# Reordering the first norm and the last layer's gate rows in a four-layer adaLN kernel

**Profile.** One profiled execution on the slowest core, in us unless ns is written; L12 is line 12 of the kernel. 1 busy time (PEld: TensorE's weight loads), 2 busy tenths in 40 slices (PEclk: granted clock), 3 DMA queues, 4 the chain that ended last, 5 costly groups with the idle time before them and its releaser, 6 DMA issues.

```text
span 4151.6 us, 77967 instructions
## 1 busy us (share of the span) xinstructions
PE 3767.8 (91%) x25067; PEld 2529.9 (61%) x25067; DVE 3238.5 (78%) x11883; ACT 2228.8 (54%) x6889; POOL 1281.9 (31%) x1084
## 2 busy tenths in 40 slices
PE   6999999999999998989989978989978999899735
PEld 5777777777777776666654434335555666555533
DVE  6888888888888886667769986777886778788561
ACT  4877777778777774226764433332223222577401
POOL 1333333333333331014537865540000000222007
PEclk9999999999999998998999999999977999899757
DMA  2000000000000001211000000000000000000203
GB/s 121 2 1 2 1 2 1 2 1 2 2 2 2 2 1 51 88 55 62 2 2 0 0 10 1 1 0 1 1 1 32 1 1 1 31 2 2 62 9 52
DMA packets 30835, 63.57 MB, mean 15 GB/s; under 512 B 3424, under 2 KB 19808, under 8 KB 29152
## 3 DMA queue, kind: packets, MB, share of 16 engines
q1 hardware_dynamic: 24288, 52.29, 3.6%
q0 software_dynamic: 6144, 6.30, 0.9%
HBM read 49.93 MB, written 8.65 MB: 14 GB/s over the span
## 4 chain that ended last, share of the span: by engine, by line
PE 71%; DVE 15%; issue 7%; ACT 5%; POOL 2%; DMA 1%; DVEq 0%; POOLq 0%; ACTq 0%; SPq 0%
PE ps L462 9%; PE ps L501 9%; PE ps L170 8%; PE ps L443 6%; PE ps L486 5%; PE ps L1573 3%; PE ps L1544 3%; PE ps L1542 3%; DVE gbbc L2189 2%; PE ps L2137 2%; PE ps L2150 2%; PE ps L919 2%; DVE gbbc L2178 2%; DVE gbbc L2184 2%; PE ps L897 2%
## 5 line engine op out<-in xcount | busy, mean ns | idle before, releaser
L587 DVE CUSTOM_DVE_ANT_0 T<-ps,C 128x128 f32<-128x128 f32 x2048 | 451.4, 286 | 1.9
L734 POOL TENSOR_TENSOR W<-W,T 128x512 f32<-128x512 f32 x256 | 260.7, 1039 | 525.3 <-DVE T L623 525.3
L681 ACT ACTIVATE W<-T 128x128 f32<-128x128 f32 x1024 | 396.0, 391 | 46.0 <-DVE T L608 46.0
L734 POOL TENSOR_TENSOR T<-T 128x512 f32<-128x512 f32 x256 | 260.8, 1039 | 484.9 <-DVE T L623 484.9
L462 PE MATMUL ps<-T 64*128 64x128 f32 (+1 forms) x4096 | 405.5, 338 | 4.3 <-DVE T L587 4.3
L462 PEld LDWEIGHTS ps<-T 64*128 64x128 f32 x4096 | 344.6, 187 | 85.6 <-issue 64.5
L681 ACT ACTIVATE T<-T 128x128 f32<-128x128 f32 x1024 | 396.2, 391 | 0.0
L501 PE MATMUL ps<-W,gbbc 128*64 128x256 f32 x3072 | 388.1, 388 | 3.1 <-ACT T L698 3.1
L598 DVE COPY_PREDICATED W<-gbbc,ps 128x512 f32<-128x512 int32 x512 | 342.7, 721 | 38.0 <-PE ps L170 38.0
L170 PE MATMUL ps<-C,T 128*128 128x128 f32 (+1 forms) x1617 | 264.1, 301 | 63.4 <-DVE T L294 33.5
L170 PEld LDWEIGHTS ps<-C,T 128*128 128x128 f32 (+1 forms) x1617 | 196.0, 149 | 141.1 <-issue 45.5
(11 more groups left out here) (403 smaller groups left out, 8801.2 us busy)
## 6 DMA issues: line engine op xcount, KB each, us to landing
T<-crow_dram SPq DMA_DIRECT2D x128, 128.0 KB, 3.0
W<-in_l1f_dram SPq DMA_DIRECT2D x1, 6152.0 KB, 18.3
W<-in_l0a_dram SPq DMA_DIRECT2D x1, 5172.5 KB, 24.7
W<-in_l2f_dram SPq DMA_DIRECT2D x1, 3160.0 KB, 11.2
W<-in_l3f_dram SPq DMA_DIRECT2D x1, 3076.0 KB, 10.9
W<-in_sm_dram SPq DMA_DIRECT2D x1, 2729.0 KB, 10.3
W<-in_l0f_dram SPq DMA_DIRECT2D x1, 2256.0 KB, 29.4
X<-in_x_dram SPq DMA_DIRECT2D x1, 2048.0 KB, 12.9
```

The source lines that it names most:

```text
L587: done(e.tensor_tensor_reduce(sm[:, at:at + 128], src, m, 1.0, -3.0e38, ALU.add, ALU.max, mx[:, col:col + 1]), s["masked"], x == (3 if ban ...
L681: done(e.activation(a.Pr[i % 4][:, at:at + w_], a.Sm[i % 2][:, at:at + w_], ACT.Exp, bias=a.ngs[i % 4][:, c:c + 1], scale=a.scale, accum_o ...
L734: e.tensor_tensor(pr, pr, a.rins[i % 4][:, c:c + 4].unsqueeze(2).broadcast_to([P, 4, 128]), ALU.mult).then_inc(s["norm"].sem, 1)
```

**Starting point.**

| what | value |
|---|---|
| time, median of three runs | 4152.79 us (4151.6 to 4167.44) |
| the profiled execution's own time | 4153.31 us |
| its span | 4151.6 us |
| TensorE busy | 91% of the span |
| VectorE busy | 78% |
| ScalarE busy | 54% |
| chain that ended last: TensorE, VectorE, ScalarE | 71%, 15%, 5% |
| x, from issue at 1.72 us to landing | 12.9 us |
| one late count round in the last layer | 2.37 us, of which TensorE waits 1.77 us for VectorE |
| four transposes between two counts | 1.09 us |
| granted TensorE clock, 3890 to 3912 us, 3918 to 3935 us, 3935 to 3990 us | 0.50, 0.65, 0.50 |

**Reference program.**

```python
x = L0_attn_x
mod = (_silu(L0_c) @ L0_wmod).reshape(16, 6, 1, -1)        # likewise in each layer
sa, ca, ga, sb, cb, gb = (mod[:, n] for n in range(6))
ga = (2 * (ga >= 0) - 1) * jnp.maximum(jnp.abs(ga), 0.25)  # gb likewise
h = _layernorm(x) * (1 + ca) + sa
x = x + ga * attention(h)
h = _layernorm(x) * (1 + cb) + sb
x = x + gb * feed_forward(h)
...
# feed_forward of the last layer: each of 8 experts takes the 512 rows with the highest scores
scores = (x_flat @ Wg.T).T
top_vals, token_idx = jax.lax.top_k(scores, 512)
token_w = softmax(top_vals)
xg = x_flat[token_idx]
y = ((silu(xg @ W1.T) * (xg @ W3.T)) @ W2.T) * token_w
out = zeros.at[token_idx].add(y)
```

**Modification.** The load of x is issued first, then the modulation's parameters, then the constants. VectorE takes the statistics of ten tiles ahead of its modulation steps and of 22 tiles after them. ScalarE instead of VectorE copies the four PSUM banks of the modulation; VectorE's last steps on the columns come after the first eight normalized tiles. In the last layer the gate rows stand between counts 9 to 12, in other banks, the transposes between counts 1 to 8, and ScalarE takes the exponential before its copies.

```diff
+def modulation_out_act(k, e, ls):
+    for l in ls:
+        e.wait_ge(*k.s_mmm(l + 1))
+        k.ca.then(e.activation(k.modT[:, 96 * l:96 * l + 96], k.bank[l][:, 0:96], ACT.Copy, bias=0.0, scale=1.0))
...
 def modulation_dve(k, m, e):
...
-    for l in range(4):
-        e.wait_ge(*k.s_mmm(l + 1))
-        c.then(e.tensor_copy(k.modT[:, 96 * l:96 * l + 96], k.bank[l][:, 0:96]))
+def modulation_last_dve(k, m, e):
+    c = k.cd
+    e.wait_ge(k.dsem["const"], 16)
+
+    e.wait_ge(k.ca.sem, 4)
...
-def layernorm_dve(k, n, e, *ends):
+def layernorm_dve(k, n, e, between=None):
...
+        if i == 7 and between is not None:
+            between()
...
-def layernorm_act(k, n, e):
+def layernorm_act(k, n, e, between=None):
     e.wait_ge(*k.s_var(n.th + 1))
     e.activation(n.v1, n.v1, ACT.Sqrt, bias=0.0, scale=1.0).then_inc(k.s_std.sem, 1)
+    if between is not None:
+        between()
...
 def pick_pe(k, f, e):
...
-    e.wait_ge(*k.s_rows(4 * f.gate.no + 4))
+    e.wait_ge(*s["asked"](1))
+    transpose(k, e, banks[0][0:8, 0:128], f.mx).then_inc(s["answered"].sem, 1)
+    e.wait_ge(*s["asked"](2))
+    e.matmul(banks[1][:, 0:8], k.C["ones"][0:8, :], f.top[0:8, :], start=True, stop=True).then_inc(s["answered"].sem, 1)
     e.matmul(k.bank[7][:, 0:128], k.C["ones"], k.C["tri"], start=True, stop=True)
     e.matmul(k.bank[7][:, 128:256], k.C["tri"], k.C["ones"], start=True, stop=True).then_inc(s["numbers"].sem, 1)
-    pick_back(k, f, e, 0)
-    e.wait_ge(*s["asked"](1))
-    transpose(k, e, banks[0][0:8, 0:128], f.mx).then_inc(s["answered"].sem, 1)
-    pick_back(k, f, e, 1)
-    e.wait_ge(*s["asked"](2))
-    e.matmul(banks[1][:, 0:8], k.C["ones"][0:8, :], f.top[0:8, :], start=True, stop=True).then_inc(s["answered"].sem, 1)
-    pick_back(k, f, e, 2)
-    pick_back(k, f, e, 3)
     for n in range(COUNTS):
         e.wait_ge(*s["asked"](n + 3))
         e.matmul(banks[n % 2][:, 0:8], k.C["ones"], f.c8, start=True, stop=True).then_inc(s["answered"].sem, 1)
-        if 1 <= n <= 4:
-            pick_back(k, f, e, 3 + n)
+        if 1 <= n <= 8:
+            pick_back(k, f, e, n - 1)
+        elif 9 <= n <= 12:
+            if n == 9:
+                e.wait_ge(*s["taken"](8))
+            gate_rows_pe(k, f.gate, e, (n - 9,), (k.bank[4], k.bank[3]))
...
         @block.sync
         def _(e):
+            e.dma_start(k.X[:, :], dram["x"][:, :]).then_inc(k.dsem["x"], 16)
+            load(k, e, "mods", k.T)
             load(k, e, "const", k.C_tile)
-            load(k, e, "mods", k.T)
-            e.dma_start(k.X[:, :], dram["x"][:, :]).then_inc(k.dsem["x"], 16)
...
         def _(e):
+            e.wait_ge(*d["x"])
+            for i in range(10):
+                stats(k, e, i)
             modulation_dve(k, mod, e)
-            e.wait_ge(*d["x"])
-            for i in range(NT):
+            for i in range(10, NT):
                 stats(k, e, i)
-            layernorm_dve(k, ln[0], e, k.s_mod(1))
+            layernorm_dve(k, ln[0], e, lambda: modulation_last_dve(k, mod, e))
...
             layernorm_pe(k, ln[7], e, logits_pe(k, f4, e))
-            gate_rows_pe(k, g3, e)
             pick_pe(k, f4, e)
...
         def _(e):
             modulation_act(k, mod, e)
-            layernorm_act(k, ln[0], e)
+            modulation_out_act(k, e, range(3))
+
+            def modulated():
+                modulation_out_act(k, e, (3,))
+                e.wait_ge(k.dsem["const"], 16)
+                e.wait_ge(*k.s_mod(1))
+
+            layernorm_act(k, ln[0], e, modulated)
```

More of the change, by code:

```diff
@@ L193, in modulation_plan @@
     return m
+def modulation_out_act(k, e, ls):
+    for l in ls:
+        e.wait_ge(*k.s_mmm(l + 1))
+        k.ca.then(e.activation(k.modT[:, 96 * l:96 * l + 96], k.bank[l][:, 0:96], ACT.Copy, bias=0.0, scale=1.0))
 def modulation_act(k, m, e):
-    e.wait_ge(k.dsem["const"], 16)
     e.wait_ge(k.dsem["mods"], 16)
@@ L248, in gate_rows_plan, with gate_rows_pe @@
     return g
-def gate_rows_pe(k, g, e):
-    for h in range(4):
+def gate_rows_pe(k, g, e, hs, banks):
+    for h in hs:
         past(e, k.s_rows, 4 * g.no + h - 1)
@@ L256, in gate_rows_pe, with gate_rows_act @@
             b = 4 * h + j
-            done(e.matmul(k.bank[7 - h % 2][:, 128 * j:128 * j + 128], g.col[:, b:b + 1].broadcast_to([P, 128]),
+            done(e.matmul(banks[h % 2][:, 128 * j:128 * j + 128], g.col[:, b:b + 1].broadcast_to([P, 128]),
                           k.C["ident"], start=True, stop=True), k.s_row, j == 3)
-def gate_rows_act(k, g, e):
+def gate_rows_act(k, g, e, banks):
     for h in range(4):
         e.wait_ge(*k.s_row(4 * g.no + h + 1))
-        e.activation(k.gbbc[:, 512 * h:512 * h + 512], k.bank[7 - h % 2][:, :], ACT.Copy).then_inc(k.s_rows.sem, 1)
+        e.activation(k.gbbc[:, 512 * h:512 * h + 512], banks[h % 2][:, :], ACT.Copy).then_inc(k.s_rows.sem, 1)
 def layernorm_plan(k, l, sub, no, region, th=None):
@@ L280, in layernorm_plan @@
     return n
-def layernorm_dve(k, n, e, *ends):
+def layernorm_dve(k, n, e, between=None):
     e.wait_ge(*k.s_aggr(32 * (n.no + 1)))
-    for s, v in ends:
-        e.wait_ge(s, v)
     e.tensor_scalar(n.v1, n.var, 1e-5, None, ALU.add).then_inc(k.s_var.sem, 1)
@@ L1412, in fold_act @@
     gate_groups_act(k, f, e)
-    gate_rows_act(k, f.gate, e)
+    gate_rows_act(k, f.gate, e, (k.bank[7], k.bank[6]))
     for u in range(72 + FOLD_LAG):
@@ L1817, in back @@
                      scale=1.0).then_inc(s["taken"].sem, 1)
+    e.wait_ge(*s["shifted"](1))
+    e.activation(f.E0, f.E0, ACT.Exp, bias=0.0, scale=1.0).then_inc(s["gexp"].sem, 1)
     number = k.bank[7][:, 0:128]
@@ L1824, in pick_act @@
     e.activation(f.own, k.bank[7][:, 128:129], ACT.Copy, bias=0.0, scale=1.0).then_inc(s["numbered"].sem, 1)
-    for g in range(2):
+    for g in range(8):
         back(g)
[L1827 to L1830, removed]
+    gate_rows_act(k, f.gate, e, (k.bank[4], k.bank[3]))
     for x in range(8):
@@ L2871, in _ @@
             layernorm_pe(k, ln[1], e, logits_pe(k, f0, e))
-            gate_rows_pe(k, g0, e)
+            gate_rows_pe(k, g0, e, range(4), (k.bank[7], k.bank[6]))
             fold_pe(k, f0, e)
@@ L2879, in _ @@
             layernorm_pe(k, ln[5], e, logits_pe(k, f3, e))
-            gate_rows_pe(k, g2, e)
+            gate_rows_pe(k, g2, e, range(4), (k.bank[7], k.bank[6]))
             moe_pe(k, f3, e)
```

**Forecast.** Two short stretches where TensorE does not set the pace, the first norm and last layer's routing, hold everything after them. Gains of 11.9 and 4.2 us, together 16.1, plus 1 us for the clock, gave 4136 us (4128 to 4145).

**Effect.** About level: a run takes 0.36% less time than it did.

The kernel after the change takes 4139.03 us, the median of 12 runs, against 4154.13 us for the kernel before in its own 12 runs: a ratio of 0.9964, with an interval of 0.995 to 0.9978, that is 15 us less. The forecast was 4136 us (4128 to 4145). The profiled execution took 4136.18 us with a span of 4134.4 us, 17.2 us less than the span before.

What follows compares the result with a forecast made beforehand.

Steps and rivals of the forecast that it cites:

- the first HT tile 11.9 us earlier: First norm: with statistics under the modulation's matmuls, the first HT tile starts at about 28.5 instead of 40.45 us.
- the statistics leave the serial chain: First norm: ten pairs of statistics fit before the modulation's matmuls, 22 need 8.7 us under them, ending near 24.1 us.
- the modulation's matmuls start at 15.4 us: First norm: parameters land some 2.3 us later behind x, so the matmuls run from about 15.4 to 25.8 us.
- the root at the end of the statistics: First norm: statistics end near 24.1 us, root and eight rows near 27.1, then column work takes 1.4 us.
- returns 6.5 us: Last layer: VectorE's request waits from 3912.74 to 3919.24 us; moving the gate rows away returns 6.5 us.
- 0.7 for the slower clock: Last layer: the answers and the first counts may run at TensorE's slower clock, costing 0.7 us.
- 1.6 for four longer count rounds: Last layer: eight row passes may take 2.2 us against 1.77 us left, so four rounds grow 0.4 us each.
- net 4.2: Last layer: gain of 4.2 us left from 6.5 us after the costs of 0.7 and 1.6 us.
- 1 us for a smaller idle gap ahead of the attention: Before the attention: a smaller idle gap may bring TensorE's higher clock a little sooner, gaining 1 us.
- The feared way to the other side: First attention: denser start keeps TensorE's clock low, losing over 40 us, about 4176 us; chance of slower 0.03.

**Why the prediction was right, and which of its steps were not.**

**The main cause.** The forecast of 4136 us (4128 to 4145) covers the measured 4139.03 us. The kernel became 15 us faster chiefly because the first attention starts 12 us earlier: its first matmul at 36.57 instead of 48.55 us. With the part at the first norm alone the time fell by 13.0 us (4140.04 against 4153.07 us, ratio 0.9969, 0.9946 to 0.9992), and with it alone the last layer's routing, from the copy of the scores to the finished row numbers, took 124.9 us as before (125.05). The prediction had the first HT tile 11.9 us earlier; it came 11.5 us earlier (28.98 against 40.45 us), and ScalarE then wrote all of HT in 7.5 instead of 8.1 us. It is not a higher clock of TensorE over the launch: the mean granted clock was 0.937 before and 0.936 after.

**Why the first norm is shorter.** The step said that the statistics leave the serial chain and run under the modulation's matmuls. Two runs confirm that it is mainly this overlap and not the early x by itself. With x loaded last and all statistics behind VectorE's modulation steps the first attention still starts at 39.23 us; with x loaded first but all statistics ahead of those steps it starts only at 44.05 us. What ScalarE's copies of the banks and the later column steps bring was not measured apart; both runs have them.

**A right number by wrong steps.** The prediction had the modulation's matmuls start at 15.4 us because the parameters land later; they started at 15.32 us, but held by something else. The parameters' first use was at 12.64 us, where the prediction had them land near 12.0, VectorE's part was done at 14.46 us (14.03 + 0.43), and the matmuls then waited for the constants, which land last now, at 15.27 us. The prediction also missed that removing ScalarE's first wait, the one for the constants, takes a table load out of the chain: 1.28 us before at 9.77 us, behind the parameters, and after at 0.80 us, when ScalarE has nothing else to do. The other way, it had the root at the end of the statistics; they end at 23.15 us, about 1 us earlier than forecast, but ScalarE copies a bank, loads the root's table for 1.28 us and takes the root only at 24.78 us. "ScalarE: Activation LUTs" of the Trainium skill, section "What ACT_TABLE_LOAD costs", gives about 1283 ns for such a load; the trace agrees with 1.28 us at each of the three places. The section adds about 1380 ns of drain to every switch; here the trace differs, the next activation starts 0.01 us after the load ends. These errors nearly cancelled: HT starts at 28.98 us, forecast 28.5. That the number came so close is luck. The load of the kernel before, then four lines of the kernel after:

```profile
9.77 1.28 ACT L200 ACT_TABLE_LOAD   x1 [9.77 <-DMA T<-in_mods_dram]
```

```profile
0.80 1.28 ACT L205 ACT_TABLE_LOAD   x1 [0.80 <-PEq L3089]
...
15.32 10.42 PE L213 MATMUL ps<-T 128*128 128x16 f32 x48 [15.32 <-DMA C<-in_const_dram]
...
23.49 1.28 ACT L322 ACT_TABLE_LOAD   x1
24.78 0.23 ACT L322 ACTIVATE rs<-rs 128x32 f32<-128x32 f32 x1
```

**The last layer.** The step said that taking the gate rows from ahead of VectorE's request returns 6.5 us, less 0.7 for the slower clock and 1.6 for four longer count rounds, net 4.2. With this part alone the routing took 119.7 us instead of 125.05: 5.4 us. The 6.5 us came back nearly whole, as the transpose that answers the request now starts 0.14 us after it. But the gate rows held TensorE for only 4.8 us of that wait, to 3917.51 us; the rest was a wait for ScalarE's copy of them (0.78 us), two matmuls and four transposes, which the change moves behind the request too. The slower clock cost 0.5 us where 0.7 was put: 0.3 from the first answer to the first count (3.43 instead of 3.13 us) and 0.2 in the round behind it. The 1.6 us were the mis-sized term: eight row passes do take 2.06 us at the slow clock, near the prediction's bound of 2.2, but the count round with them took 2.38 us and one without 2.37. The pass time was set against TensorE's idle time alone; the matmul ends of the profile overlap what comes next, and the rows' weight loads took 1.83 us and still had 0.16 us to spare. The two rounds behind the rows were even shorter, 2.16 and 2.17 us, the first of them at a granted clock of 1.00. When the rows were made twice, the first round did grow, to 4.01 us.

**A cost that the prediction did not have.** With the exponential ahead of ScalarE's copies, GpSimd's casts of its result fell on VectorE's steps between the first two counts, and that round took 3.60 us instead of 2.71. With the exponential put after the gate rows it took 2.90 us. So 0.7 us was GpSimd beside VectorE, and the remaining 0.2 us fits the slower count matmul (0.60 against 0.39 us). "SBUF — State Buffer" of the Trainium skill, section "Who interferes with whom", says that VectorE instructions with two SBUF inputs contend with GpSimd instructions that read SBUF; the trace agrees for the 0.60 us tensor operation, 0.42 us when GpSimd was elsewhere.

**The clock.** The prediction added 1 us for a smaller idle gap ahead of the attention. The lead did grow from 12.0 to 13.3 us within the first attention, but the kernel with the last layer's part alone, which has the same program as the kernel before up to there, reached the same place 1.0 us ahead of it. So this gain is not shown to be the change's. The granted clock of the attention's first 10.45 us shows how it comes about: 0.52 before, with 42.2 us from the first matmul to the later group, but 0.67 and 41.1 us in that kernel with the same old first norm. The new first norm gave 0.67 and 40.9 to 41.1 us in three executions, and 0.84 and 40.0 us in a fourth. The same program thus got different clocks there. The feared way to the other side, a low clock through the first attention at a price of 40 us, did not come: the lead grew there.

**Why the time is uncertain by more than the terms.** The change was timed from 4129.34 to 4150.48 us, and its fastest and slowest executions had a mean granted clock of 0.938 and 0.932. One pair of traces shows such a difference in a stage that no edit touched. The kernel with doubled gate rows has the same program as the kernel after up to the last layer, and writes HT for the first layer's feed-forward norm within 0.6 us of it (1584.6 and 1584.0 us); for the second layer's it does so at 2165.1 us and the kernel after at 2147.6 us. The stretch table for that stage (length, busy time and count by engine, granted clock, DMA) has for the kernel after:

```profile
1600.00:2147.00 547.00, 512.57 (x4202) 334.85 (x4202) 381.59 (x1732) 269.92 (x556) 153.92 (x134) 0.94 0.14 44
```

and for the kernel with doubled rows:

```profile
1600.00:2147.00 547.00, 518.35 (x4092) 338.49 (x4091) 373.33 (x1699) 263.53 (x541) 150.90 (x132) 0.90 0.14 44
```

The mean granted clock was 0.94 and 0.90, and TensorE got through 4202 and 4092 matmuls in the same 547 us. What set the clock there is not shown. A difference of 5 us must therefore be read from its own stage, as above, and not from one or a few whole times.

**What to carry to other kernels.**

Look for a stretch where one engine's long serial work follows another's: here 12.6 us of statistics came after 10.4 us of matmuls on which they do not depend, and putting most of them beside those was worth more than loading their input early. A change of order moves waits that were not meant: check on each engine what the first instruction now waits for, where table loads fall, and what another engine runs beside. When the part changed is 0.1 to 0.3% of the time, prove it by the length of its own stage: the routing took 119.3 to 119.7 us in four kernels with the same program there, while whole executions of one kernel spread over 20 us.

**What the runs showed of the hardware that was not expected.**

With the gate rows made twice, TensorE was busy almost without a gap through four count rounds, and its granted clock went from 0.50 (1.2 GHz) to 1.00 (2.4 GHz): 16 passes took 3.76 us, then 2.86, then 2.03 us in three successive rounds, and three rounds behind them still took 2.16 us instead of 2.37 before the clock fell to 0.50 again. So the doubled rows lengthened the routing by 1.7 us and not by four times the 1.6 us of the first round. Work that fills TensorE between small dependent matmuls thus paid back part of its cost here.

GpSimd beside VectorE lengthened a step on eight elements a partition from 0.17 to 0.57 us in one round, while ScalarE's copy (1.03 us) and the count's passes (0.60 us) beside the same GpSimd work kept their durations. It was not always VectorE that paid: a tensor operation from 3906.73 us kept its 0.43 us, and the GpSimd cast that started 0.01 us behind it took 0.68 us, where the same cast took 0.40 us before and after.
